# An attention projection as three fp32r products, and four steps in new places

**Trace summary.** The page is one execution under the profiler, slowest core; times in us unless marked ns, Lnnn a source line. Parts: engine busy times, 40 slices in busy tenths (PEclk is TensorE's granted clock), DMA queues, the critical chain, the costliest instruction groups (busy, mean ns, idle before and its releaser), DMA issues. The chain is left out here.

```text
span 729.1 us, 11314 instructions
## 1 busy us (share of the span) xinstructions
PE 710.0 (97%) x4084; PEld 586.5 (80%) x4084; DVE 565.2 (78%) x1124; ACT 433.7 (59%) x731; POOL 182.5 (25%) x155
## 2 busy tenths in 40 slices
PE   8899899999999999999999999999999999999997
PEld 6446575877888988898888889988988889888786
DVE  6626686998966868896788598968877888767994
ACT  3631445355448677578657685668585775866522
POOL 1100101000004333434345334533342643121000
PEclk9999999999999999999999999999999999999999
DMA  8500122030002646655566455745654766424960
GB/s 287 218 2 1 58 95 79 1 120 4 2 1 67 204 152 218 219 187 170 175 216 227 142 174 195 242 148 176 218 159 143 196 225 208 142 81 140 341 204 29
DMA packets 46184, 106.92 MB, mean 147 GB/s; under 512 B 9421, under 2 KB 34000, under 8 KB 38576
## 3 DMA queue, kind: packets, MB, share of 16 engines
q1 hardware_dynamic: 39312, 88.49, 37.3%
q0 software_dynamic: 6816, 17.71, 7.4%
HBM read 89.39 MB, written 17.69 MB: 147 GB/s over the span
## 5 line engine op out<-in xcount | busy, mean ns | idle before, releaser
L986 ACT ACTIVATE hid<-psU,b 128x512 f32<-128x512 f32 (+2 forms) x280 | 152.5, 579 | 128.7 <-issue 76.2
L708 PE MATMUL psD<-w,hhi 128*128 128x512 f32 x824 | 214.9, 400 | 2.4 <-DVE x_sb L1378 1.1
L708 PEld LDWEIGHTS psD<-w,hhi 128*128 128x128 f32 x824 | 147.5, 188 | 33.4 <-ACT hhi L989 2.6
L1334 DVE TENSOR_TENSOR hlo<-hid,hhi 128x512 fp32r<-128x512 f32 x206 | 138.2, 691 | 44.9 <-ACT hhi L989 42.8
L1384 DVE TENSOR_TENSOR w<-raw,w 128x1024 fp32r<-128x1024 f32 x112 | 133.3, 1218 | 2.6 <-ACT w L878 2.1
L430 POOL DMA_INDIRECT token_out<-fold,dst x71 | 89.5, 1260 | 168.2 <-DVE fold L1378 162.4
L422 POOL DMA_INDIRECT xin<-token_in,src x71 | 79.3, 1116 | 208.9 <-DVE src L1579 105.3
L684 PE MATMUL psU<-xhl,w 128*128 128x512 f32 (+1 forms) x448 | 124.8, 360 | 0.3 <-DVE xhl L1241 0.3
L678 PE MATMUL psU<-xhl,w 128*128 128x512 f32 (+1 forms) x448 | 124.5, 359 | 0.0
L680 PE MATMUL psU<-xhl,w 128*128 128x512 f32 (+1 forms) x448 | 124.1, 358 | 0.0
L714 PEld LDWEIGHTS psD<-w,hlo 128*128 128x128 f32 x824 | 111.3, 188 | 11.0 <-DVE hlo L1334 1.7
(11 more groups left out here) (213 smaller groups left out, 591.0 us busy)
## 6 DMA issues: line engine op xcount, KB each, us to landing
raw<-in_wpack SPq DMA_DIRECT2D x58, 1024.0 KB, 5.6
xT<-token_out SPq DMA_DIRECT2D x32, 256.0 KB, 4.6
token_in<-z_sb SPq DMA_DIRECT2D x8, 512.0 KB, 3.5
out<-x_sb SPq DMA_DIRECT2D x16, 256.0 KB, 4.9
b<-in_b2pack SPq DMA_DIRECT2D x29, 128.0 KB, 5.0
x_sb<-in_x SPq DMA_DIRECT2D x6, 512.0 KB, 7.8
xin<-token_in,src POOLq DMA_INDIRECT x71, 3.7
token_out<-fold,dst POOLq DMA_INDIRECT x71, 4.5
```

The lines of the kernel that those rows point to most:

```text
L708: mm(acc, hhi[:, part], wpair[slot][:, :, c * D:(c + 1) * D], start=(c == 0), stop=False)
L986: last = nc.scalar.activation(hid[:, n % 4, i * rows:(i + 1) * rows], acc, ACT.Relu, bias=b1[:, u % 2, m:m + 1])
L1334: V.tensor_tensor(hlo[:, part], hid[:, n % 4, :], hhi[:, part].bitcast(F32), ALU.subtract).then_inc(hlo_ready, 1)
```

**Timings so far.**

| | us |
|---|---|
| median of 3 runs | 732.78 (730.52 to 733.04) |
| profiled execution | 730.89 |
| its span, first to last instruction | 729.1 |
| TensorE busy | 710.0 (97%) |
| VectorE busy | 565.2 (78%) |
| ScalarE busy | 433.7 (59%) |
| GpSimd busy | 182.5 (25%) |

**Task.**

```python
n = layernorm(x)
q = n @ Wq + bq;  k = n @ Wk + bk
pooled_q = per head: softmax over the tokens of (q @ Wqa + bqa) / 4, weights q
mixed_qk = k * pooled_q
pooled_k = per head: softmax over the tokens of (mixed_qk @ Wka + bka) / 4, weights mixed_qk
x = x + (pooled_k * q) @ Wt + bt + q

z = layernorm(x) * rsqrt(mean square + 1e-8) * norm_weight
shared = relu(z @ sw1 + sb1) @ sw2 + sb2
top two of sigmoid(z @ router_w.T), their weights divided by their sum
x = x + shared + sum over the two of weight * (relu(z @ ew1[e] + eb1[e]) @ ew2[e] + eb2[e])
```

**Change tried.**

- `project` takes three fp32r products: the rows' high part by the mix's high part, low by high, high by low, each 128x128 by 256, four times. The high part of the rows (`xhigh`, by `rows_high` on ScalarE, eight copies of 128x1024) lies where weights come later; the low part (`xlow`, by `rows_low` on VectorE) overwrites `xT`, after the second scores have read it. The mix's parts (`mhl`) come from `mix_out` on ScalarE and `mix_low` on VectorE, in one buffer for both batches.
- `mix` signals its matrix before the two matmuls of the bias (`m_ps`, then `crow_ps`). The banks of batch 0's pairs are exchanged.
- All rows of the first three groups are normalised by ScalarE (`z_rows`), those of the last by VectorE (`last_z_rows`).
- `split_hi` and `first_lo` of tile 0 move to later places; `first_lo(1, 1)` comes behind the first four low parts, ahead of the routing.
- `softmax_bias(1, 1)` comes ahead of `add_rows(4)`; `add_rows` now ends with a drain each time, and `turn_z` and `pool_rows` change places.
- In the last three tiles VectorE makes the high part of groups 3 and 7 (`high_by_dve`), one `combine` follows each output row, and three in the second and two in the third tile stand between low parts.

```diff
+            xlow = projection.enter_context(nc.sbuf_tensor("xlow", [P, SH, KD, 512], F32R))
         xT = sb("xT", [P, SH, KD, 512])
...
+        xhigh = [w[:, 1 + b].rearrange("p s (i k n) -> p (s i) k n", k=KD, n=512) for b in range(B)]
...
+        high_by_dve = [j < 4 if g == 0 else kinds[g] in "BC" or (g >= SA + SLOTS and j % 4 == 3) for g in range(NG) for j in range(2 * nrow[g])]
...
# mix
+                last.then_inc(m_ps[b], 1)
                 for n in range(KD):
                     last = mm(psD[0:32, b, 0:D], bqrep[:, n, :], gt[:, b, n, :], start=(n == 0), stop=(n == KD - 1))
-                last.then_inc(m_ps[b], 1)
+                last.then_inc(crow_ps[b], 1)
...
-            proj_bank = [2 * (q % 2) if q < NT // 4 else q % 4 for q in range(NT // 2)]
+            proj_bank = [2 * ((q + 1) % 2) if q < NT // 4 else q % 4 for q in range(NT // 2)]
...
# project
+                pe.wait_ge(xhigh_ready, n + 1)
                 for tt in range(2):
-                    t = 2 * q + tt
                     for k in range(KD):
-                        mm(pair[:, tt, :], xT[:, t // 4, k, t % 4 * P:(t % 4 + 1) * P], mt[:, b, k, :],
-                           start=(tt == 0 and k == 0), stop=False)
+                        mm(pair[:, tt, :], xhigh[b][:, n % 4, k, cols[tt]], mhl[:, 0, k, :], start=(tt == 0 and k == 0), stop=False)
+                pe.wait_ge(xlow_ready, n + 1)
+                for tt in range(2):
+                    for k in range(KD):
+                        mm(pair[:, tt, :], xlow[:, n, k, cols[tt]], mhl[:, 0, k, :], start=False, stop=False)
+                if q % (NT // 4) == 0:
+                    pe.wait_ge(m_low[b], 1)
+                for tt in range(2):
+                    for k in range(KD):
+                        mm(pair[:, tt, :], xhigh[b][:, n % 4, k, cols[tt]], mhl[:, 1, k, :], start=False, stop=False)
...
# TensorE's order
             project(6)
+            pool_rows(1, 1)
             turn_z(0)
-            pool_rows(1, 1)
             turn_z(1)
-            turn_z(2)
             turn_pooled(1, 1)
             project_pooled(1, 1)
             project(7)
             mix(1)
+            turn_z(2)
+            project(8)
             turn_z(3)
-            project(8)
...
# ScalarE's order
-            rows_outs(12, 16)
+            rows_outs(12, 14)
+            rows_high(0)
+            rows_high(1)
+            rows_outs(14, 16)
             exponentials(0, 1)
             probs_out(0, 1)
-            split_hi(0, 0, 0)
+            rows_high(2)
+            rows_high(3)
...
             mix_out(0)
-            split_hi(1, 0, 1)
+            for n in range(4, 8):
+                rows_high(n)
+            split_hi(0, 0, 0)
             exponentials(1, 1)
-            z_rows_odd(0)
             probs_out(1, 1)
+            z_rows(0, 8)
             act.wait_ge(nw_loaded, 16)
             z_out(0)
+            pooled_out(1, 1)
             z_out(1)
-            pooled_out(1, 1)
-            z_out(2)
             mix_out(1)
-            z_out(3)
-            z_rows_odd(1)
-            z_outs(4, 8)
-            z_rows_odd(2)
+            z_outs(2, 4)
+            z_rows(8, 16)
+            z_outs(4, 6)
+            split_hi(1, 0, 1)
+            z_rows(16, 20)
+            z_outs(6, 8)
+            z_rows(20, 24)
             turned_hi(0)
...
# VectorE's order
             softmax_bias(0, 1)
+            rows_low(0)
...
+            rows_low(1)
...
+            rows_low(2)
             pooled_key(0)
             reciprocal_sum(1, 0)
+            rows_low(3)
+            mix_low(0)
             dve.wait_ge(bt_loaded, 16)
             bias_row(0)
             add_groups(1, 0)
-            first_lo(0, 0)
+            add_rows(0)
             pooled_query(1)
...
             row_max(1, 1)
+            add_rows(3)
             head_max(1, 1)
-            second_moments(0)
+            second_moments_of(0)
+            softmax_bias(1, 1)
             add_rows(4)
-            softmax_bias(1, 1)
-            z_rows_even(0)
+            z_offsets(0)
+            rows_low(4)
             add_rows(5)
             add_rows(6)
             reciprocal_sum(1, 1)
             V.tensor_copy(rwT.rearrange("p k n -> p (k n)"), rw_in).then_inc(rw_ready, 1)
+            rows_low(5)
+            add_groups(1, 1)
+            rows_low(6)
+            pooled_key(1)
+            rows_low(7)
+            add_rows(7)
+            second_moments_of(1)
+            mix_low(1)
+            bias_row(1)
+            z_offsets(1)
+            add_rows(8)
+            first_lo(0, 0)
+            add_rows(9)
             first_lo(0, 1)
...
+            add_rows(10)
+            add_rows(11)
+            second_moments_of(2)
             first_lo(1, 0)
...
             add_rows(12)
-            z_rows_even(2)
+            z_offsets(2)
             add_rows(13)
             add_rows(14)
+            add_rows(15)
+            second_moments_of(3)
             turned_lo(0)
-            z_rows_even(3)
+            last_z_rows()
...
             lows(0, 0, 4)
+            first_lo(1, 1)
...
# last three tiles, VectorE
-                hidden(g)
+                for first, last in ((0, 2), (2, 4), (4, 6), (6, 8)):
+                    lows(g, first, last)
+                    if first < 2 * min(3, g - SA - SLOTS + 1 + (g == SA + SLOTS + 1)) and g > SA + SLOTS and done < 13:
+                        combine(done, 4 * nth[g])
+                        done += 1
...
-                    while done < NT // 2 and done < 2 * (4 * (g - SA - SLOTS) + q + 1):
-                        combine(done, 2 * done + 2 <= 4 * nth[g] + q + 1)
+                    if done < NT // 2:
+                        combine(done, 4 * nth[g] + q + 1)
                         done += 1
```

**Effect.** Faster: a run takes 1.1% less time than it did.

The changed kernel takes 723.39 us, the median of six runs (722.72 to 725.51); the kernel before takes 731.78 us in six runs beside it (730.52 to 733.04). The ratio is 0.9894, with a 95% interval of 0.9878 to 0.991. The forecast was 723.2 us in a range of 719.3 to 727.4. The profiled execution took 722.72 us with a span of 720.9 us, against 730.89 and 729.1.

What follows compares the result with a forecast made beforehand. TensorE was taken as the bound. The attention stage's -6.0 us and the last three tiles' -2.6 us summed to -8.6 us, from 731.8 to 723.2 us (chance 0.63), in a range of 719.3 to 727.4 us.

Steps and rivals of the forecast that it cites:

- The products: Projection on TensorE: 12 fp32r matmuls at 0.116 us make a pair 0.43 us shorter, 6.9 us over 16 pairs.
- Two of the recorded signs: Projection, changed profile: 12 matmuls per pair in 1.4 us would confirm; a pitch above 0.13 us per product would refute.
- The new waits: Batch 1 of the attention stage: added TensorE waits costing +0.8, +0.25 and +0.9 us.
- project(0) earlier: Batch 0: the mix releases its copy before the two bias matmuls, so project(0) starts 0.4 us earlier.
- the wait for the probabilities: Attention stage: softmax_bias(1,1) ahead of add_rows(4) cuts TensorE's 0.9 us wait to about 0.3, -0.6 us.
- the bias row: At project(8), batch 1: mix_low(1) and bias_row(1) come late behind VectorE's queue, +0.8 us.
- the first up product: After the router: ScalarE's ordered queue makes TensorE wait 0.5 us here, part of a +0.9 us term.
- `rows_low(6)` ahead of the second mix: Batch 1: this subtraction, in front of pooled_key(1) on VectorE, holds the mix by 0.25 us.
- The tail: Last three tiles: spreading combinations and moving casts ends most of VectorE's lag, -2.6 us, bounds 0 and -3.3.
- A: Attention stage: VectorE and ScalarE become the bound, half of 6.0 us is given back; 726.2 us, chance 0.16.
- B: Last three tiles gain nothing: combinations between low parts still hold hlo, or a token load is late; 725.8 us, chance 0.12.
- C and its variant: Projection: weight loads lie in series, 759 us, or fp32r misses its rate at 0.234 us, 746 us; chance 0.04.

Runs made afterwards that it cites:

- sixteen: Changed kernel with a fourth product (low by low), 16 matmuls per pair instead of 12; 728.89 us in its one profiled run.
- no_bias: Changed kernel without the matmul that adds the bias row in the projection; 719.94 us in its one profiled run.
- four_fp32: Changed kernel with four fp32 matmuls per pair again, on the high parts alone, low products left out; 726.89 us in its one profiled run.
- spread_only: Changed kernel with spread combinations kept but the last three tiles' high-part casts all on ScalarE again; 722.63 us in its one profiled run.
- full_rows: Changed kernel with the bias matmul's operands widened from 2 to 128 partitions, zeros in the new ones; 723.97 us in its one profiled run.
- tail_only: Kernel before with only the new tail (casts of groups 3 and 7 on VectorE, combinations spread); 728.37 us, ratio 0.9948.
- fill: Changed kernel with three extra 256-column matmuls into an unread bank where TensorE waits at about 16 us; 723.62 us, ratio 0.9884.
- lo_back: Changed kernel with first_lo(1, 1) in batch 1's projection, ahead of add_rows(12), not behind the first low parts; 725.43 us in its one profiled run.
- best: Changed kernel with 128-row bias, three extra matmuls at 16 us, tail casts on ScalarE, and reordered VectorE and ScalarE queues; 718.76 us, ratio 0.9815.

**Why the prediction was right, point by point.**

**The products: the mechanism held, the size was off.** The step "A pair then costs 12 x 0.116 + 0.43 = 1.82 us instead of 2.25: 0.43 us less, and 16 x 0.43 = 6.9 us" was the term that was mis-sized. The pitch of 0.116 us was right (0.117 in `sixteen`). Missing was the change to the 2-row bias matmul and back, 0.2 us in the neighbouring products (`no_bias`), which the fp32 form showed less of: 2.34 a pair where 1.82 + 0.43 make 2.25. The rows to see it were there, since the earlier trace rows has the next pair 0.1 us late. Measured: 0.30 x 16 = 4.8 us, 4.35 of it in `four_fp32`. Two of the recorded signs missed with it: the 12 products take 1.61 us a pair and not 1.4, 0.134 each with the change of shape in, which is above the 0.13 that was to count as wrong; inside a run of products it is 0.117.

**The new waits were smaller than assumed, and this made it good.** From the mix of batch 0 to that of batch 1 the timelines give 4.48 us: eight pairs 2.4, project(0) earlier 0.57 (the prediction said 0.4), the wait for the probabilities 0.87 (0.6), and a turn of z of some 0.5 us that moved behind the mix: 4.3. From there to the end of the last pair they give 1.61: eight pairs 2.4, less the turn of 0.5, less 0.41 for the bias row and 0.1 for the second part of the mix (0.8 was assumed in all), and 0.19 of an old wait gained: 1.6. The router then waits 0.49 (0.4). For the first up product and for `rows_low(6)` ahead of the second mix the prediction had 0.5 and 0.25; the one waits 0.15, of the other no row shows anything. Together 5.4 to 5.6 us, where the sum had 6.0.

**The tail was right in size and nearly in cause.** -2.66 us against -2.6, and the predicted loss of 0.7 in the second tile against a measured 0.74 (from its first up product to the next tile's are 695.01 - 672.17 = 22.84 us; 22.10 in spread_only). The prediction gave the lag to combination and cast together; the runs show that without the cast there is none. No load of token rows was waited for.

**Rivals.** A, VectorE and ScalarE as the bound, did not come, but it was near: at 2.04 us a pair the router already waits 0.49 us. At 1.65 us (`full_rows`) 2.41 of the 3.96 us that TensorE was busy less were waited away, 1.47 of them at the router, and at 1.42 (`no_bias`) 4.6 of 7.5 us. Had the products saved what I wrote, part of A would probably have come; no run has just that pair. B did not come; the tail gained. C and its variant are ruled out by the pitch of 0.117 us. "TensorE: Matmul & The Clock Gate" of the Trainium skill (Part 3, "What overlaps and what doesn't") would have a weight load overlap only with matmuls of other row groups. The loads here show the opposite: 128 rows after 128 run 0.12 and 0.23 us ahead (`full_rows`); the load of 2 rows after 128, and the load of 128 behind it, do not.

**The chances.** Two errors of 2.1 us (products) and about 1.5 us (waits, and the steps at project(0) and the probabilities) had opposite signs. That they nearly cancel is luck: the forecast of 723.2 against 723.39 is better than its terms.

**What to carry to other kernels.**

A pitch taken from a run of equal matmuls is good for the inside of such a run; at each change of shape, here from 128 rows to 2 and back, read the cost from the starts on both sides of it, and try whether zeros that make the shapes equal are cheaper. When a bound engine gets shorter work, the places of small steps in the other queues gain weight (the softmax bias 1.56 us instead of 0.87, the last subtraction 0.96 at the router), so they are costed beside the new pace and not the old. Two edits with one aim are to be run apart: of the tail's two, the casts gave back 0.7 us of what the spread alone won.

**What the hardware showed that I had not expected.**

**TensorE's clock early on.** Of the six runs of the changed kernel two took 725.51 and 724.81 us, with a mean granted clock of 0.995; the others took 722.72 to 723.66 at 0.999 or 1.0. The kernel before has such runs too. The profiles of `full_rows` and `tail_only` caught one, the changed kernel's own did not. First `full_rows`, then the changed kernel (columns as for the stretches above):

```profile
15.00:18.00 3.00, 1.33 (x24) 0.97 (x23) 2.55 (x10) 1.18 (x3) 1.64 (x1) 1.00 1.12 376
...
21.00:24.00 3.00, 2.22 (x13) 0.68 (x16) 1.67 (x9) 0.60 (x1) 1.64 (x1) 0.50 1.03 412
```

```profile
15.00:18.00 3.00, 1.56 (x25) 1.13 (x24) 2.56 (x10) 1.41 (x4) 1.50 (x1) 1.00 1.11 380
18.00:27.00 9.00, 6.74 (x53) 3.55 (x53) 7.43 (x34) 5.75 (x13) 1.64 (x1) 1.00 1.01 407
```

A granted clock of 0.50 is the lower of the two levels, 1.2 instead of 2.4 GHz. In `full_rows` TensorE had waited 1.67 us for normalised rows just ahead, the 16 score matmuls then took 3.64 us instead of 1.92, and the mix of batch 0 began at 54.51 us instead of 51.67. The four runs of `fill`, with work in that wait, lie between 723.18 and 723.88 us, none with the 2 us more. But four of the six runs of the changed kernel, without that work, show no drop either, and `lo_back` waits 1.67 us at the same place and keeps a granted clock of 1.00 there. So four in a row may be chance, and whether the wait is the cause stays open. In `best`, which has the same work there, the profiled execution shows the lower level between 27 and 31 us, after TensorE had been busy 1.91 of 3.0 us, and it is the longest of the five runs.

**GpSimd beside VectorE.** The third power step took 2.56 us in the changed kernel and 1.64 in `best`:

```profile
98.58 2.56 POOL L424 TENSOR_TENSOR zscale<-vare,posm 128x8 f32<-128x8 f32 x1 [11.00 <-DVE vare L1124]
```

```profile
100.23 1.64 POOL L424 TENSOR_TENSOR zscale<-vare,posm 128x8 f32<-128x8 f32 x1 [9.83 <-DVE vare L1125]
```

In the first VectorE runs the weight subtraction `first_lo(1, 0)` at 98.42 us, which reads two operands from SBUF; in `best` that subtraction has moved away and an addition out of PSUM stands there. In all ten other kernels with the subtraction in that place the step takes 2.55 us. The Trainium skill, "GPSIMD Engine Reference" (1. Specifications), says that GpSimd shares its SBUF interfaces with VectorE, with contention when VectorE's instruction has two SBUF inputs; these rows agree. It is not the whole account: the fourth step of the changed kernel takes 1.64 us (from 107.52), although two subtractions with two SBUF inputs start beside it at 108.00. In the kernel before, where such a subtraction already runs when the fourth step starts (113.45 and 113.61 us), the step takes 2.02 us. These rows, of the changed kernel and of the kernel before:

```profile
107.52 1.64 POOL L424 TENSOR_TENSOR zscale<-vare,posm 128x8 f32<-128x8 f32 x1 [6.38 <-DVE vare L1124]
...
108.00 1.29 DVE L1290 TENSOR_TENSOR xhl<-xT,xhl 128x512 fp32r<-128x512 f32 x2 [0.57 <-ACT xhl L945]
```

```profile
113.61 2.02 POOL L415 TENSOR_TENSOR zscale<-vare,posm 128x8 f32<-128x8 f32 x1 [8.54 <-DVE vare L1091]
...
113.45 1.29 DVE L1241 TENSOR_TENSOR xhl<-xT,xhl 128x512 fp32r<-128x512 f32 x2
```

VectorE waited only 0.21 us for the third step (at 101.24 us), as an addition and its statistics stood between, so it cost little here; the prediction, which took GpSimd's steps as unchanged, had no term for it.
